# One cross attention rebuilt in half-batch steps, with the next stage's first steps among its last

### Which function is being tuned?

```python
# x (8, 256, 128), ctx_768 (8, 256, 96), mask (8, 256)
x = x + L0_xattn(ctx_768, layernorm(x), mask, ...)   # the changed stage, below
x = x + L0_ffn(layernorm(x), ...)     # two layers: local attention (8 heads of 64, window 64), gated FFN
x = x + L1_xattn(layernorm(x), ctx_768, ...)         # 8 heads of 64
x = x + L1_ffn(layernorm(x), ...)                    # fake-quantised gated FFN

def L0_xattn(x, latents, mask, ...):                 # x is ctx_768 here; 2 heads of 64
    xn = layernorm(x) * ln_x_g + ln_x_b
    ln = layernorm(latents) * ln_l_g + ln_l_b        # the second norm of the latents
    q = ln @ Wq.T
    k, v = split(concat([xn @ Wkv.T, ln @ Wlkv.T], axis=1))   # 256 + 256 keys
    attn = einsum(rmsnorm(q) * qn_g / 8, rmsnorm(k) * kn_g)   # per head, 256 x 512
    attn = softmax(where(mask, attn, -max))
    return (attn @ v) @ Wo.T + bo
```

### What does the change do?

The first cross attention gets two steps to a batch, one for each token tile, with both heads in a step, in the bank scheme of the local attention. Its batches are written out, without a loop. The two norms of the latents become one: the mean and variance of x give the scale of both at once. The context's norm and the output bias go to GpSimd; the reciprocal roots of a batch's q and k norms are one operation of twelve columns in place of three of four. One copy of a projection leaves raw keys and values together. Two batches of projections are made ahead of the first scores, and the mask enters through a matmul with eight rows. Steps 11 to 15 of the sixteen are interleaved, on every engine, with steps -5 to -1 of the local attention, and step 0 follows on; output products and residuals of A trail into its first steps.

```diff
-LN_PARTS = [(0, 4), (4, T)]
+LN_PARTS = [(0, 4), (4, 8), (8, T)]
...
+A_STEPS = 2
+A_UNITS = B * A_STEPS
+A_FIRST = [("t", 0), ("ctx", 0), ("lat0", 0), ("lat1", 0), ("t", 1), ("ctx", 1), ("lat0", 1), ("lat1", 1),
+           ("qk", 0), ("kc", 0), ("t", 2)]
+A_MID = [["qk", "kc"], ["W"]]
+A_END = [["ctx", "lat0", "lat1"], ["t"]]
...
+FIRST_STEPS = range(A_UNITS + T + 1)
...
-            def a_norm(f, p, k):
-
-                wait_apart(pool,
-                           (sem("A_ss"), f * 3 + k + 1))
-                rsqrt(rsA[:, k, :], ssA[:, k, :], rtmp[:, 0:4], 1e-16, ALU.max, "A_tmp", f * 3 + k + 1,
-                      1.0 / DH).then_inc(sem("A_rs"), 1)
-                wait_apart(pool,
-                           (sem("A_rs"), f * 3 + k + 1),
-                           (sem("A_raw"), f * 3 + k + 1))
-                raw = qkr[:, k, D:2 * D] if k < 2 else kcr[:].rearrange("p j d -> p (j d)")
-                r = rsA[:, k, 2:4] if k < 2 else rsA[:, k, :]
-                n = raw.shape[1] // DH
-                rawh = raw.rearrange("p (n d) -> p n d", n=n)
-                if k < 2:
-                    ts(rq[:, p, k, :], rsA[:, k, 0:2], DH ** -0.5, None, ALU.mult).then_inc(sem("A_rq"), 1)
-                tt(rawh, rawh, r.unsqueeze(2).broadcast_to([P, n, DH]), ALU.mult).then_inc(sem("A_kn"), 1)
-
-            def a_front(f, p, ks):
...
+            def a_rstd(part):
+
+                at = slice(*LN_PARTS[part])
+                pool.wait_ge(sem("A_stats"), part + 1)
+                ts(ltmp[:, 0, at], mv[:, at, 1], 1.0 + 1e-5, 1e-10, ALU.mult, ALU.add)
+                ts(ltmp[:, 1, at], mvc[:, at, 1], 1e-5, None, ALU.add).then_inc(sem("A_ltmp"), 1)
+                pool.wait_ge(sem("A_ltmp"), part + 1)
+                tt(rstdA[:, :, at], ltmp[:, :, at], neghalf[:, :, at], ALU.pow).then_inc(sem("A_rstd"), 1)
...
+            def a_context(b):
...
+                for j in range(2):
+                    t = b * 2 + j
+                    i = ts(xn[:, j, :], ctxs[:, t, :], mvc[:, t, 0:1], rstdA[:, 1, t:t + 1], ALU.subtract, ALU.mult)
+                i.then_inc(sem("A_xn"), 1)
...
+            def a_bias(b):
+
+                pool.wait_ge(sem("A_hn"), b + 1)
+                xb = x[:, b * 2:b * 2 + 2, :]
+                tt(xb, xb, boA[:].unsqueeze(1).broadcast_to([P, 2, D]), ALU.add).then_inc(sem("A_bias"), 1)
...
+            def a_norm(b):
+
+                pool.wait_ge(sem("A_ss"), 3 * b + 3)
+                ts(rtmp[:], ssA[:], 1.0 / DH, 1e-16, ALU.mult, ALU.max).then_inc(sem("A_tmp"), 1)
+                pool.wait_ge(sem("A_tmp"), b + 1)
+                tt(rsA[:], rtmp[:], neghalf[:, 0, 0:12], ALU.pow).then_inc(sem("A_rs"), 1)
+                pool.wait_ge(sem("A_rs"), b + 1)
+                for name in ("lat0", "lat1", "ctx"):
+                    _, k, turn = a_piece(name, b)
+                    pool.wait_ge(bank_free[k], 2 * turn + 2)
+                rl = rsA[:, 0:8].rearrange("p (j n) -> p j n", j=2)
+                rc = rsA[:, 8:12].rearrange("p (j n) -> p j n", j=2)
+                kl = avl[:, b % 3, :, D:2 * D].rearrange("p j (n d) -> p j n d", n=2)
+                kc = avc[:, b % 3, :, 0:D].rearrange("p j (n d) -> p j n d", n=2)
+                tt(kl, kl, rl[:, :, 2:4].unsqueeze(3).broadcast_to([P, 2, 2, DH]), ALU.mult).then_inc(sem("A_kn"), 1)
+                tt(kc, kc, rc.unsqueeze(3).broadcast_to([P, 2, 2, DH]), ALU.mult).then_inc(sem("A_kn"), 1)
+                ts(rq[:, b % 3], rl[:, :, 0:2], DH ** -0.5, None, ALU.mult).then_inc(sem("A_rq"), 1)
...
+                    for u in FIRST_STEPS:
+                        a_step(u)
+                        if 0 <= u - A_UNITS + B_AHEAD["k"] < T:
+                            b_turned(u - A_UNITS + B_AHEAD["k"])
...
-                def body(b, p, where):
-                    for s in range(n):
-                        u = b * n + s
-
-                        s2, p2 = (s - 2, p) if s >= 2 else (n + s - 2, 1 - p)
-                        lag = s >= 2 or where != "first"
-                        if lag:
-                            turn_probs(u - 2, s2)
-                        scores(u, s, b, p, where)
-                        lag = lag and s % 2
-                        if lag and s == 1:
-                            sum_values(u - 2, s2, p2)
-                        for name in pieces_of(s, where):
-                            make_piece(where, b, name, p)
-                        if lag and s != 1:
-                            sum_values(u - 2, s2, p2)
-
-                over_batches(pe, body)
...
+            def a_scores(u):
+
+                b, j = u // A_STEPS, u % A_STEPS
+                if u >= 2:
+                    for par in range(2):
+                        pe.wait_ge(pT_full[par], u - 1)
+                for par in range(2):
+                    mm(c_bank(u, par), pick[:, b, :], maskb[:], start=True, stop=False)
+                if j == 0:
+                    a_wait_copied(b, "qk", "kc")
+                for par in range(2):
+                    at = slice(par * DH, par * DH + DH)
+                    mm(c_bank(u, par), qTA[at, b % 2, j * P:(j + 1) * P], kTA[at, b % 2, :], start=False, stop=True) \
+                        .then_inc(s_full[par], 1)
+
...
+            def a_step(u):
+
+                if u < A_UNITS:
+                    a_turn(u)
+                for name, b in a_pieces(A_MID, u):
+                    a_make(name, b)
+                if u < A_UNITS:
+                    a_values(u)
+                if u + 2 < A_UNITS:
+                    a_scores(u + 2)
+                for name, b in a_pieces(A_END, u):
+                    a_make(name, b)
...
+            for name, b in A_FIRST[:-1]:
+                a_make(name, b)
             pe.wait_ge(sem("masked"), 1)
-            attention()
+            for u in range(2):
+                a_scores(u)
...
+                    for u in FIRST_STEPS:
+                        a_step(u)
+                        if u - A_UNITS == B_STEPS[0]:
+                            pe.wait_ge(sem("ld_B0"), 3 * 16)
+                            pe.wait_ge(sem("ld_wqkv"), 64)
+                            pe.wait_ge(sem("bands"), 1)
+                        if u - A_UNITS in B_STEPS:
+                            b_step(0, u - A_UNITS)
...
+            def a_step(u):
+
+                if u + 1 < A_UNITS:
+                    a_exps(u + 1, 1)
+                if u < A_UNITS:
+                    for par in range(2):
+                        a_copy(u, par)
+                for name, b in a_pieces(A_MID, u):
+                    if name != "W":
+                        a_take(name, b)
+                if u + 1 < A_UNITS:
+                    a_exps(u + 1, 0)
+                for name, b in a_pieces(A_END, u):
+                    a_take(name, b)
...
-            def ln_latents(part, lo, hi, nth):
-
-                dve.wait_ge(sem("ln_stats"), part * 2 + 1)
-                dve.wait_ge(sem("ln_rstd"), part * 3 + 1)
-                for t in range(lo, hi):
-                    i = ts(lat[:, t, :], x[:, t, :], mv[:, t, 0:1], rstd[:, t:t + 1], ALU.subtract, ALU.mult)
-                then(i, "lat_bn", 2 * nth + 1)
-                for t in range(lo, hi):
-                    i = nc.vector.bn_stats(bst[:, t, :], lat[:, t, :])
-                then(i, "lat_bn", 2 * nth + 2)
-                for t in range(lo, hi):
-                    i = nc.vector.bn_aggr(mvl[:, t, :], bst[:, t, :])
                 if hi == LN_PARTS[part][1]:
...
+            def a_latents(b):
...
+                    t = b * 2 + j
+                    i = ts(hn[:, j, :], x[:, t, :], mv[:, t, 0:1], rstdA[:, 0, t:t + 1], ALU.subtract, ALU.mult)
+                i.then_inc(sem("A_hn"), 1)
...
+            def a_max(u):
+
+                b, j = u // A_STEPS, u % A_STEPS
+                for par in (1, 0):
+                    dve.wait_ge(s_full[par], u + 1)
+                    red(mx[:, u % 2, par:par + 1], c_bank(u, par).unsqueeze(1), AXX, ALU.max, negate=True).then_inc(sem("A_mx"), 1)
+                    dve.wait_ge(sem("A_mx"), u * 2 + 2 - par)
+                    if par:
+                        dve.wait_ge(sem("A_rq"), b + 1)
+                    tt(nb[:, u % 2, par:par + 1], mx[:, u % 2, par:par + 1], rq[:, b % 3, j, par:par + 1], ALU.mult) \
+                        .then_inc(nb_full[par], 1)
+
+            def a_scale(u, par):
+
+                dve.wait_ge(e_full[par], u + 1)
+                r = rden[:, u % 2, par:par + 1]
+                nc.vector.reciprocal(r, den[:, u % 2, par:par + 1]).then_inc(sem("A_rden"), 1)
+                dve.wait_ge(sem("A_rden"), u * 2 + 2 - par)
+                ts(pc[:, u % 2, par, :], pc[:, u % 2, par, :], r, None, ALU.mult).then_inc(p_full[par], 1)
+
...
+            def a_step(u):
+
+                b = u // A_STEPS
+                if u + 1 < A_UNITS:
+                    a_scale(u + 1, 1)
+                if u % A_STEPS == 0:
+                    if b + 3 < B:
```

(327 more changed lines are left out.)

443 lines of the change are left out of this document (173 added, 270 removed).

### What did one profiled run look like?

How to read it: one execution, slowest core, us unless ns; L and a number is a source line. 1 busy time by engine, 2 the same in 40 slices (tenths; PEclk the granted TensorE clock), 3 DMA queues, 4 the chain that set the end, 5 groups by cost and what they waited for, 6 DMA issues and landing times. The chain is left out here.

```text
span 829.3 us, 16357 instructions
## 1 busy us (share of the span) xinstructions
PE 663.0 (80%) x5506; PEld 444.9 (54%) x5539; DVE 588.9 (71%) x1527; ACT 495.5 (60%) x1447; POOL 392.0 (47%) x462
## 2 busy tenths in 40 slices
PE   0788888846899998697689999779879999998242
PEld 0344444423566666455356666645557777776212
DVE  3656666546799997465599999745467777778386
ACT  1346555525789897332589889723367777776153
POOL 5645544439899994110999999411111111111202
PEclk9689999989999999899799999989989999999675
DMA  7600000000010010101101010000000000000001
GB/s 207 141 2 1 0 0 0 0 1 19 21 28 21 21 33 22 56 0 26 23 21 27 21 34 21 21 1 1 0 1 2 1 2 2 1 1 1 1 1 51
DMA packets 20202, 17.23 MB, mean 21 GB/s; under 512 B 7219, under 2 KB 15869, under 8 KB 20030
## 3 DMA queue, kind: packets, MB, share of 16 engines
q1 hardware_dynamic: 20126, 16.26, 7.8%
HBM read 8.91 MB, written 1.05 MB: 12 GB/s over the span
## 5 line engine op out<-in xcount | busy, mean ns | idle before, releaser
L1159 ACT ACTIVATE pc<-PS,nb,rsq 128x128 f32<-128x128 f32 x256 | 113.9, 463 | 2.7 <-DVE nb L1509 2.1
L774 PE MATMUL PS<-wqkv,hB 128*128 128x512 f32 x192 | 107.6, 646 | 4.7 <-DVE rsin L1495 1.5
L1211 ACT ACTIVATE pc<-PS,nb 128x256 f32<-128x256 f32 x128 | 58.9, 472 | 45.9 <-DVE nb L1646 45.9
L500 POOL TENSOR_TENSOR zx<-x,mvt 128x256 f32<-128x256 f32 x16 | 10.5, 659 | 115.4 <-DVE mvt L1392 115.3
L782 PEld LDWEIGHTS PS<-ident,rot 128*128 128x128 f32 x256 | 32.5, 146 | 57.3 <-issue 41.3
L477 POOL TENSOR_TENSOR rsk<-btmp,neghalf 128x8 f32<-128x8 f32 x32 | 60.5, 1891 | 5.9 <-POOL btmp L472 5.9
L1646 DVE TENSOR_REDUCE nb<-PS 128x2 f32<-128x512 f32 x64 | 40.8, 680 | 24.4 <-PE PS L960 24.4
L1491 DVE TENSOR_TENSOR rot<-PS,xeff 128x512 f32<-128x512 f32 x64 | 44.1, 689 | 19.6 <-ACT sq L1147 18.9
L782 PE MATMUL PS<-ident,rot 128*128 128x128 f32 x256 | 41.0, 285 | 20.2 <-POOL rot L569 20.0
L477 POOL TENSOR_TENSOR rsq<-btmp,neghalf 128x8 f32<-128x8 f32 x32 | 53.3, 1666 | 5.9 <-POOL btmp L472 5.9
L1518 DVE TENSOR_TENSOR pc<-pc,rden 128x512 f32<-128x512 f32 x64 | 53.2, 831 | 2.2
(11 more groups left out here) (227 smaller groups left out, 1773.6 us busy)
## 6 DMA issues: line engine op xcount, KB each, us to landing
V<-V SPq DMA_DIRECT2D x48, 128.0 KB, 2.2
wqkv<-in_L_ffn_wqkv SPq DMA_DIRECT2D x2, 768.0 KB, 5.1
out<-x SPq DMA_DIRECT2D x4, 256.0 KB, 2.3
x<-in_x SPq DMA_DIRECT2D x1, 768.0 KB, 5.3
ctxT<-in_ctxT SPq DMA_DIRECT2D x1, 768.0 KB, 7.0
w<-in_L_ffn_w SPq DMA_DIRECT2D x2, 341.0 KB
ctxs<-in_ctx SPq DMA_DIRECT2D x1, 576.0 KB, 6.5
gel<-in_bands SPq DMA_DIRECT2D x1, 512.0 KB, 7.0
```

The source lines that it names most:

```text
L774: i = mm(ps, hB[:, b % 2, j * P:(j + 1) * P], wqkv[:, w * INNER:(w + 1) * INNER], start=True, stop=True)
L1159: i = af(pc[:, g % 2, par, c * P:(c + 1) * P], c_bank(g, par)[:, c * P:(c + 1) * P], ACT.Exp, bias=nb[:, g % 2, at], scale=rsq[:, g % 8, 2 ...
L1211: i = af(pc[:, u % 2, par, n * S:(n + 1) * S], c_bank(u, par)[:, n * S:(n + 1) * S], ACT.Exp, bias=nb[:, u % 2, par * 2 + n:par * 2 + n + ...
```

### How fast was the old version?

| | us |
|---|---|
| time, median of three runs | 829.25 |
| time of the profiled execution | 831.05 |
| its span | 829.3 |
| TensorE (PE) busy | 663.0 (80%) |
| VectorE (DVE) busy | 588.9 (71%) |
| ScalarE (ACT) busy | 495.5 (60%) |
| GpSimd (POOL) busy | 392.0 (47%) |

### What was predicted before the run?

The prediction took TensorE as the fullest engine, with about 3 us of waits between engines per batch and pipelines draining and refilling behind the loop. Sum: 829.25 - 19 (overlap) - 5 (shorter waits) = 805 us; range 795 to 816.

### Did it help?

Faster: a run takes 4.6% less time than it did.

The changed kernel takes 793.82 us (median of ten runs, 790.19 to 798.21), beside 831.95 us for the kernel before in the same comparison (827.42 to 840.86): a ratio of 0.9543, 95% interval 0.9502 to 0.9585. That is 38 us less, where 24 us had been forecast.

The account below looks back on a forecast made before the run.

Parts of the forecast that it names:

- the matrix work stays: Whole change: TensorE's matrix work was taken as unchanged, so no time was forecast to be gained from it.
- folded norms and wider small operations shorten the waits by 1 us a batch: Steady batches of the first cross attention: shorter waits between engines, 1 us off each of five batches, 5 us.
- the overlap is worth 19 us, with TensorE the fullest engine in it: Filling of local attention moved into the first attention's last five half-batch steps: about 60 us instead of 79, TensorE 57.
- the start is even: Kernel start: one norm of the latents less against two batches prepared ahead of the first scores, no net change.

### Why was the prediction wrong?

The direction was right; the size was not. Forecast was 805 us, 24 us less, from 19 us for the overlap, 5 us for shorter waits in the loop, and an even start. Measured were 793.82 us, 38 us less.

The step that failed first is the sentence that the matrix work stays. It stays in number, 5506 instructions in both kernels, but not in time. **The main cause of the gain is that the change puts the scores of the two heads side by side on TensorE.** Each is a product over 64 rows, head 0 on partitions 0 to 63 and head 1 on 64 to 127. With other work between them a head took 1.12 us; side by side both took 1.13 us. A batch fell from 17.07 to 13.94 us, with 14.34 and 11.16 us of TensorE busy in it and the same 2.7 to 2.8 us idle. With nothing changed but the order mask, scores, mask, scores the batch went back to 16.25 us and TensorE's busy time to 13.46 us, and on one chip the kernel took 821.19 us beside 793.08 us for the changed one: 28.1 us. Some 18 us of these are, as an estimate, eight batches of 2.3 us at full clock; the others go with a lower mean clock (0.91 against 0.98 in 70 to 140 us), whose cause stays open. On another chip, with the two stages one after the other in both kernels, the same order cost 25.9 us (803.23 to 829.14 us).

The Trainium skill has a page for such products: "TensorEngine Tiling (Array Packing)", in its Overview, gives a speedup of up to 2x where the contraction is 64 or less and the array works as independent tiles. This trace agrees: 13.5 to 6.8 us for the scores of three batches.

The step "folded norms and wider small operations shorten the waits by 1 us a batch" had no part of it right: TensorE's idle time in a batch did not fall. The 5 us that the sum took for five batches became 17.1 us (from the values of batch 1 to those of batch 6 it took 86.3 us before and 69.2 us after), with the pairing as its greatest part. The remaining 0.8 us of the 3.1 us a batch are again TensorE's busy time, among it the turning of probabilities, eight in a row in place of four (7.4 to 6.2 us in three batches).

The step "the overlap is worth 19 us, with TensorE the fullest engine in it" was too large. With the two stages one after the other the kernel took 803.23 us, about 9 to 10 us over the changed one (793.08 and 793.82 us, on other chips; the ratios to the kernel before leave 2 to 4 us, with intervals that overlap, and the last tile in the profiles 6 to 12 us). On one chip, with the heads apart in both kernels, the overlap was worth 9.9 us (829.14 to 819.26 us). Up to the first turning of the local attention the lead was near the forecast: 18.9 us (186.00 to 167.15 us), 3.0 of them lost earlier in the run without the overlap. The sums behind it were too large, though: from the turning of step 11 on, the stretch took 42.9 us and not about 60, with TensorE busy for 34.2 us and not 57, and VectorE as full (34.1 us). From the first turning on, GpSimd sets the pace, up to 8.6 us a tile with hardly a gap in its row, and the three rescalings that the overlap puts between its tiles take back 2.7 to 3.1 us each. I had added up GpSimd's busy time for the stretch of the overlap alone (as 43 us, where two and a half batches of 8.1 us and the filling's 25.0 us make 45), and not followed its row to the end of the layer.

The step "the start is even" hid two things. By the first product with the values the changed kernel is 10.4 us ahead (38.02 against 48.41 us), and then TensorE stands for 10.0 us, as GpSimd waits for statistics that are not needed yet. With that one wait moved later the profiled span fell by 8.9 us, to 779.6 us, and the kernel took 782.24 us.

With both the pairing and the overlap taken back the kernel took 829.14 us. Pairing (26 to 28 us) and overlap (about 10 us) so add up to what the change gained, 38 us, within the scatter of the kernel before, whose median was 832 to 840 us in these comparisons. How much of the 28 us the clock would have cost anyway stays open.

### What carries over to other kernels?

Before you write that matrix work stays, look at which matmuls become neighbours: here two of 64 rows on different halves of the partitions cost as much as one when they stood side by side (1.13 us for both), and a matmul of 8 rows between them undid it. What an overlap is worth is what is left at the last step of the engine that sets the pace behind it, here GpSimd (some 10 us), and not the lead at its first (some 20 us). And put work that waits for later data behind what the next step needs: here GpSimd's wait of 14.8 us held up the context of batch 3 behind it, and TensorE stood for 10.0 us.

### What did the runs show of the hardware?

- A matmul of 8 rows between two of 64 rows was enough to lose the overlap; other matmuls between them were not tried. Mask and scores of both heads took from 108.74 to 111.54 us, 2.8 us, against 1.66 us (92.54 to 94.20 us) with both masks ahead.
- The granted clock fell more in the changed kernel with the order mask, scores, mask, scores, in both of its runs: 0.73 and 0.75 in 20 to 70 us, 0.91 and 0.91 in 70 to 140 us, where the changed kernel itself had 0.90 and 0.79, then 1.00 and 0.98. The kernel before, with its heads apart too, had 0.80 and 0.98, so that the order alone is not shown to be the cause. In the first run with the heads apart the clock fell in the middle of steady batches too, at 90 us with no idle stretch of TensorE over 1.44 us in the 18 us before it; in 92 to 95 us it was 0.50, the lower of the two levels (1.2 GHz), and two records of scores took 2.07 us in place of 1.12.
